# An attention block on eight cores: TensorE without its opening products on a filled operand

### What does this kernel compute?

```python
q = x @ wq + bq          # 512 -> 64
k = x @ wk + bk          # 512 -> 64
v = x @ wv + bv          # 512 -> 512
energy = jnp.einsum('bnr,bmr->bnm', q, k)
attn = jax.nn.softmax(energy, axis=-1)
out = jnp.einsum('bnm,bmd->bnd', attn, v)
out = out @ wo + bo
return out + x
```

### What does the change do?

The 20 products, the operand `warm`, its two memsets and their semaphore are taken out. TensorE's first instructions are the products of the first weight row, behind the same waits as before.

```diff
-    WARM = 20
...
-        warm = prob_hi[0]
...
-        s_warm = sem("s_warm")
...
         @block.vector
         def _(dve):
-            for i, value in enumerate((1.328125, -1.6640625)):
-                cols = read(warm[:, 0:XC]).rearrange("p (n b) -> p n b", b=2)[:, :, i]
-                nc.vector.memset(cols, value).then_inc(s_warm, 1)
...
-            pe.wait_ge(s_warm, 2)
-            for _ in range(WARM):
-                nc.tensor.matmul(s_ps[1][:, 0:XC], warm[:, 0:P], warm[:, 0:XC], start=True, stop=True)
```

### Where does the old version spend its time?

One profiled execution on the slowest core, in us unless ns is written; L12 is line 12 of the kernel. 1 busy time (PEld: TensorE's weight loads), 2 busy tenths in 40 slices (PEclk: granted clock), 3 DMA queues, 4 the chain that ended last, 5 costly groups with the idle time before them and its releaser, 6 DMA issues.

```text
span 271.9 us, 5248 instructions; the slowest of 8 cores (270.9 to 271.9 us)
## 1 busy us (share of the span) xinstructions
PE 267.7 (98%) x2033; PEld 225.7 (83%) x2033; DVE 235.4 (87%) x424; ACT 145.7 (54%) x260; POOL 16.5 (6%) x16
## 2 busy tenths in 40 slices
PE   8999999999999999999999999999999999999995
PEld 7788879999988888888888888888888887888884
DVE  2585999687989999899899989989998999999922
ACT  3577684774368655443856454295564353566200
POOL 0000591000000004000000100000010000000000
PEclk9999999999999999999999999999999999999999
DMA  6989400000000005910034720001562000030022
GB/s 141 295 305 349 186 0 4 1 2 0 2 0 2 0 4 93 193 25 0 4 154 158 121 36 2 0 2 78 217 122 49 4 0 4 0 154 0 2 77 77
DMA packets 7274, 19.47 MB, mean 72 GB/s; under 512 B 849, under 2 KB 1873, under 8 KB 6354
## 3 DMA queue, kind: packets, MB, share of 16 engines
q1 hardware_dynamic: 5138, 14.95, 15.9%
q0 software_dynamic: 2112, 4.19, 9.1%
HBM read 10.75 MB, written 4.19 MB: 55 GB/s over the span
## 4 chain that ended last, share of the span: by engine, by line
PE 95%; DMA 2%; SPq 1%; ACT 0%; DVE 0%; issue 0%; DVEq 0%
PE o_ps L975 46%; PE s_ps L975 12%; PE kq_ps L975 12%; PE s_ps L1077 3%; PE s_ps L1082 3%; PE s_ps L1078 3%; PE kq_ps L1077 3%; PE kq_ps L1082 3%; PE kq_ps L1078 3%; DMA ring<-in_wo_dram 2%; PE o_ps L934 2%; PE o_ps L935 2%; PE o_ps L936 2%; PE kq_ps L935 1%; PE kq_ps L936 1%; PE kq_ps L934 1%
## 5 line engine op out<-in xcount | busy, mean ns | idle before, releaser
L667 DVE TENSOR_TENSOR key_max<-ring,key_max 128x512 f32<-128x512 f32 x56 | 38.6, 688 | 5.8 <-ACT ring L498 4.9
L506 ACT ACTIVATE prob_hi<-prob 128x512 fp32r<-128x512 f32 x36 | 22.9, 636 | 37.6 <-DVE prob L721 20.4
L975 PE MATMUL o_ps<-v_hi,prob_lo 64*128 64x512 f32 x168 | 32.7, 386 | 0.0
L975 PE MATMUL o_ps<-v_hi,prob_hi 64*128 64x512 f32 x168 | 32.7, 386 | 0.0
L975 PE MATMUL o_ps<-v_lo,prob_hi 64*128 64x512 f32 x168 | 32.7, 386 | 0.0
L507 ACT ACTIVATE prob<-prob 128x512 f32<-128x512 f32 x43 | 26.7, 620 | 0.0
L742 DVE TENSOR_TENSOR key_sum<-key_sum,prob 128x512 f32<-128x512 f32 x37 | 25.4, 687 | 0.0
L728 DVE TENSOR_TENSOR prob_lo<-prob,prob_hi 128x512 fp32r<-128x512 f32 x36 | 24.6, 684 | 0.3 <-ACT prob L507 0.3
L506 ACT ACTIVATE xt_hi<-xt_in 128x512 fp32r<-128x512 f32 x18 | 11.5, 638 | 19.5 <-DVE xt_in L721 13.0
L498 ACT COPY ring<-s_ps 128x512 f32<-128x512 f32 x32 | 17.6, 591 | 5.1 <-PE s_ps L975 5.1
L975 PEld LDWEIGHTS o_ps<-v_hi,prob_hi 64*128 64x128 f32 x168 | 15.7, 184 | 3.4
(11 more groups left out here) (287 smaller groups left out, 801.7 us busy)
## 6 DMA issues: line engine op xcount, KB each, us to landing
xnat<-in_x_dram SPq DMA_DIRECT2D x4, 1024.0 KB, 9.9
xnat<-bias_row POOLq DMA_DIRECT2D x4, 1024.0 KB, 8.3
ring<-in_xT_dram SPq DMA_DIRECT2D x6, 512.0 KB, 10.0
out_dram<-xnat SPq DMA_DIRECT2D x3, 1024.0 KB, 3.9
ring<-in_wo_dram SPq DMA_DIRECT2D x4, 256.0 KB, 6.3
ring<-in_wvT_dram SPq DMA_DIRECT2D x3, 256.0 KB, 6.3
out_dram<-xnat SPq DMA_DIRECT2D x3, 256.0 KB, 2.4
xt_in<-in_xT_dram SPq DMA_DIRECT2D x2, 256.0 KB, 8.9
```

What stands on the lines that cost most here:

```text
L506: nc.scalar.activation(hi_of(n)[:, :], prob[i][:, :], ACT.Exp).then_inc(s_prob_hi, 1)
L667: nc.vector.tensor_tensor(key_max[:, :], place(u, t), before, ALU.max).then_inc(s_key_max, 1)
L975: return nc.tensor.matmul(ps, stat[rows, :], mov[rows, :], start=first, stop=last)
```

### How long did it take before?

| | before |
|---|---|
| time, two runs | 274.5 and 314.4 us, median 294.45 us |
| time of the profiled execution | 273.72 us |
| its span, slowest core | 271.9 us (cores 270.9 to 271.9) |
| granted TensorE clock, all cores | 1.000 |
| PE busy (products) | 267.7 us, 98% |
| DVE busy | 235.4 us, 87% |
| ACT busy | 145.7 us, 54% |
| TensorE's share of the chain that ended last | 95% |

### What was predicted before the run?

The prediction took TensorE to bound the kernel; a 0.5 us earlier start and a later clock rise summed to +0.8 us. From 273.7 and 274.5 us in two executions it forecast 274.8 us, range 273.6 to 276.3.

### Did it help?

Change in run time: +0.40%.

| | before | after |
|---|---|---|
| time, median | 273.88 us (13 runs) | 275.10 us (14 runs) |
| ratio to before | | 1.0040, 95% interval 1.0029 to 1.0052 |
| span of the profiled execution, slowest core | 271.9 us | 273.9 us |
| mean span of its eight cores | 271.5 us | 273.2 us |
| PE busy | 267.7 us | 265.1 us |

The kernel became 1.2 us slower: small, but clear of the noise. The profiled execution of after took 275.73 us and lies above its median. Over the 15 executions of after whose cores are on record the slowest core ran 272.9 to 274.0 us, and the mean of the eight cores 272.1 to 273.2 us; the profiled one has the highest mean of all.

The account below looks back on a forecast made before the run.

Parts of the forecast that it names:

- TensorE bounds the head and all behind it, so a delay reaches the end nearly whole: Whole kernel: TensorE is busy in every slice after the first until the last, so a head delay reaches the end almost whole.
- The first weight products start 0.5 us earlier, at 5.1 us: Kernel head: without the warm-up holding the engine, the first weight products start at about 5.1 us instead of 5.63 us.
- The clock rises about 5.9 us after the engine begins, at 10.9 us: Kernel head: the rise from 1.2 to 2.4 GHz, near 7.1 us before, comes at 10.9 us without the warm-up.
- The first two weight rows end at 13.3 us: First 24 weight products: 13.6 done by the clock's rise, the other 10.4 at 0.227 us each, ending at 13.3 us.
- That is 0.8 us later than before: End of the first two weight rows: 13.3 us against 12.5 us before, so +0.8 us.
- The sum: Net effect at the first two weight rows: +0.8 us; 0 if the clock rises at 9 us, +1.5 us at 12.5 us.
- the old end: End of the first two weight rows before the change: 12.5 us, with a wait for data until 9.45 us among them.
- the new end: Forecast end of the first two weight rows after the change: 13.3 us.
- The other side: Kernel head: clock rises by 9 us and the earlier start is kept, giving 273.4 us; no chance of its own stated.
- The time, 274.8 us: Whole kernel: 274.8 us forecast, range 273.6 to 276.3; chance 0.97 of staying within 2%.

### Why was the prediction wrong in the size, and right in the cause?

The main cause of the measured outcome, 275.10 us against 273.88 us: TensorE starts at the low clock, 1.2 GHz, and without the 20 warm-up products (products that nobody reads, made while the engine waits for its first data) it makes its first six to fourteen weight products, by core, in 0.427 us each instead of 0.227 us; before, it was four at most. With the operand filled and only the 20 products left out the kernel took 274.97 us, so it is the products and nothing around them. In the two profiled executions, on the mean of the cores the first 24 weight products took 5.96 us before (from 5.61 to 11.57 us) and 8.15 us after (4.97 to 13.12 us): 2.19 us more, of which some 1.9 us are the low clock (an estimate: about eleven products against one or two, 0.2 us each) and the rest waits for operands, as the 0.50 and 0.66 us in which cores 0 and 2 of after stood between their second and third product. They began 0.64 us earlier, as the warm-up no longer held the engine. 2.19 - 0.64 = 1.55 us is the delay of the third weight row (the first product behind those 24), and the mean span grew by 1.70 us. This pair overstates it: the profiled execution of after has the longest mean core of 15 and that of before lies near the lower end of 29. Over all of them the mean core grew by 0.8 us (medians 271.69 and 272.45 us) and the slowest core by 1.2 us (272.20 and 273.40 us). The time is the slowest core's span and 1.8 us in both kernels, so it grew by 1.2 us too; the two sets of executions were not run side by side, but the kernel that only fills the operand, run beside the 29, gives nearly the same (0.75 and 1.0 us).

- *TensorE bounds the head and all behind it, so a delay reaches the end nearly whole.* Right. In the six kernels measured (before, after, and four with other warm-ups) the start of the third weight row moved by 2.0 us and the rest of the span stayed at 259.7 to 260.1 us; 20 more warm-up products alone gave 275.99 us.
- *The first weight products start 0.5 us earlier, at 5.1 us.* Right on the mean (4.97 us), with a spread that the prediction left out: 4.17 to 5.94 us by core, by when the first weight rows landed. The warm-up had hidden that spread: before, all cores began within 5.39 to 5.68 us.
- *The clock rises about 5.9 us after the engine begins, at 10.9 us.* Right for the slow cores (core 3: 11.5 us, 6.0 us after its start), too late for others (8.1 us on core 4, 8.8 us on core 7) and for the mean, 10.0 us. 5.9 us was the rise of one core, the latest of before; the mean of its eight was 4.9 us.
- *The first two weight rows end at 13.3 us.* Near the profiled execution (12.35 to 13.89 us, mean 13.12), in part by luck: the rise was put 0.9 us later than the mean core had it, which makes some 0.4 us at the end, and the waits for operands between the first products, some 0.3 us, were put at nothing (both estimates from the means above).
- *That is 0.8 us later than before.* This is the term that failed, mis-sized: the time grew by 1.2 us. The sum follows one core and puts nothing for the spread between cores, while the time is that of the slowest of eight. The mean core did grow by 0.8 us over all executions, but the slowest by 1.2 us: it ran 0.5 us longer than the mean core before and 0.8 us longer after (medians). The profiled executions show where that can come from: the first products of the cores began within 0.3 us of each other before, and at 4.17 to 5.94 us after, and the rise followed on each core by its own delay. Part of the shortfall is a reading: the old end, 12.5 us, was taken from the chain, which puts a product's start 0.16 us later than the timeline does (12.47 and 12.31 us for the third row of core 7), while the new end, 13.3 us, is counted from the timeline's starts. Like with like the sum is about +0.95 us. And that the 0.8 us fits the mean core is luck: the old end is that of core 7, whose clock rose last of all eight, where the others began the third row at 11.18 to 11.77 us. Set against the mean, 11.57 us, the new end would have given +1.7 us, which is near the +1.55 us of the profiled pair and too much for all executions. Two other cores of before reached core 7's span of 271.9 us by other small losses: core 3 with a third row begun at 11.26 us, one of them a wait of 0.3 us for the low part of x; core 4 with one begun at 11.66 us.
- *The other side: a clock that rises by 9 us gives 273.4 us.* It did rise by then on cores 4 and 7 of after (spans 272.4 and 272.6 us), but with 1.8 us on top even these two would make 274.2 and 274.4 us, since the end that they were measured against was the latest of before; and the time is that of the slowest of eight cores, so one late core is enough to undo it.
- *The time, 274.8 us.* 275.10 us lies in the range 273.6 to 276.3; the move came out as +1.2 us on 273.88 us, where +0.8 us on about 274.0 us was forecast, between the two good runs known then. So the base was 0.1 us high and the move 0.4 us short. The change stays within 2%, where nearly all of the chance stood, but it is no case of no difference: the interval of the ratio begins at 1.0029.

Left open: what sets the moment of the rise on a given core (2.9 to 6.3 us after its unbroken work began), how the loss divides between later clock and wider spread from one execution to the next, and the 0.4 us by which the rest of the span scatters.

### What carries over to other kernels?

If TensorE is the bound and has nothing to do until the first data land, products that nobody reads are worth making in that idle time: here 20 of them, in 4.6 us, gave 1.0 to 1.2 us of 275. Here they had to run on until the real products took over (ten that stopped 0.6 to 1.3 us short brought nothing measurable, ten that ran up to them gave 0.3 to 0.5 us) and no further (40 cost 2.0 us more than 20). And where a kernel's time is that of the slowest of several cores, take each stage from all cores and several executions, and count the mean and the distance of the slowest from it as two terms; take both ends of a difference from the same view.

### What did the runs show of the hardware that was not expected?

- With one start of the work at 1.20 us on all cores, the low level ended at 5.1 us on one core and at 7.2 us on another of the same execution; in the kernel after, 2.9 us after its first product on core 7 and 6.0 us on core 3. Over 15 executions of that kernel the mean of the eight cores' spans went from 272.1 to 273.2 us. A single core or a single execution doesn't give the price of a cold start.
- The granted clock of the records stayed at 1.00 through stretches in which every product took 0.427 us instead of 0.227 us. A clock of 1.00 there is no proof of 2.4 GHz.
